# Reordering VectorE's work within a sequence of a fused attention and expert kernel

**Profile.** How to read it: one execution, slowest core, us unless ns; L and a number is a source line. 1 busy time by engine, 2 the same in 40 slices (tenths; PEclk the granted TensorE clock), 3 DMA queues, 4 the chain that set the end, 5 groups by cost and what they waited for, 6 DMA issues and landing times.

```text
span 2410.9 us, 39929 instructions
## 1 busy us (share of the span) xinstructions
PE 1987.1 (82%) x14653; PEld 1577.3 (65%) x14653; DVE 1490.8 (62%) x2803; ACT 1425.9 (59%) x2170; POOL 1014.2 (42%) x1195
## 2 busy tenths in 40 slices
PE   6788888887878788888888788898888885599898
PEld 5566666565656566666666666666665663499898
DVE  4657575756666666666665757575757577566565
ACT  6667475656566665666666657475766562244444
POOL 3434434343434434343434444444343443344344
PEclk9999899999999999999999999899999998699999
DMA  3000000000000000010100000000000002566464
GB/s 114 10 1 18 27 18 27 18 27 10 28 18 19 27 14 31 10 36 10 36 10 27 18 27 18 27 18 27 18 27 10 27 10 84 164 193 186 147 188 138
DMA packets 73665, 112.51 MB, mean 47 GB/s; under 512 B 9715, under 2 KB 52218, under 8 KB 73476
## 3 DMA queue, kind: packets, MB, share of 16 engines
q1 hardware_dynamic: 58468, 67.86, 9.8%
q0 software_dynamic: 15008, 42.10, 4.7%
HBM read 63.10 MB, written 48.65 MB: 46 GB/s over the span
## 4 chain that ended last, share of the span: by engine, by line
PE 52%; DVE 31%; ACT 11%; issue 4%; DMA 1%; another core or an unknown queue 0%; DVEq 0%; POOL 0%; SPq 0%; POOLq 0%; ACTq 0%
PE bank_o L1233 6%; PE ring L1212 6%; DVE q_lo L785 5%; PE ring L1191 5%; PE ring L1217 5%; DVE kT L780 4%; ACT prob L591 4%; PE ring L1139 3%; ACT prob L585 3%; PE ring L1140 3%; PE ring L1145 3%; PE ring L1198 2%; DVE norm L796 2%; ACT kT L598 2%; DVE stats L727 2%
## 5 line engine op out<-in xcount | busy, mean ns | idle before, releaser
L585 ACT ACTIVATE prob<-ring 128x1024 f32<-128x1024 f32 (+1 forms) x384 | 331.8, 880 | 538.2 <-PE ring L1217 533.2
L508 POOL TENSOR_SCALAR_AFFINE_SELECT prob<-prob 128x256 f32<-128x256 f32 x512 | 233.6, 472 | 884.8 <-ACT prob L591 883.9
L1212 PE MATMUL ring<-qT,kT 128*128 128x256 f32 (+3 forms) x1024 | 258.2, 357 | 185.0 <-DVE q_lo L785 133.9
L1212 PEld LDWEIGHTS ring<-qT,kT 128*128 128x128 f32 x1024 | 183.8, 206 | 270.9 <-DVE q_lo L785 133.8
L591 ACT ACTIVATE prob<-prob 128x1024 f32<-128x1024 f32 (+1 forms) x384 | 344.0, 913 | 5.3
L520 POOL TENSOR_TENSOR key_sum<-prob 128x768 f32<-128x768 f32 x128 | 235.2, 1838 | 223.2 <-PE bank_d L1247 211.4
L1233 PE MATMUL bank_o<-prob,v 128*32 128x512 f32 (+3 forms) x4096 | 304.8, 438 | 20.8 <-DVE oTh L808 8.3
L780 DVE TENSOR_TENSOR kT<-ring,kT 64x512 fp32r<-64x512 f32 x256 | 176.4, 689 | 227.4 <-ACT kT L598 224.2
L808 DVE CAST oTh<-weighed 128x512 fp32r<-128x512 f32 x128 | 65.3, 510 | 284.1 <-PE acc L1264 280.8
L1217 PE MATMUL ring<-q_lo,kT 128*128 128x256 f32 (+3 forms) x1024 | 239.1, 336 | 0.0
L1233 PEld LDWEIGHTS bank_o<-prob,v 128*32 128x32 f32 x4096 | 117.1, 110 | 181.0 <-issue 157.6
(11 more groups left out here) (224 smaller groups left out, 4835.5 us busy)
## 6 DMA issues: line engine op xcount, KB each, us to landing
xin<-first SPq DMA_DIRECT2D x71, 257.0 KB
xin<-second SPq DMA_DIRECT2D x71, 129.0 KB
xin<-base SPq DMA_DIRECT2D x71, 128.0 KB
x_next<-in_x SPq DMA_DIRECT2D x16, 512.0 KB, 4.6
x_res<-in_x SPq DMA_DIRECT2D x16, 512.0 KB, 5.1
raw_e<-in_w SPq DMA_DIRECT2D x4, 1024.0 KB, 6.6
first<-pad SPq DMA_DIRECT2D x9, 257.0 KB, 8.7
second<-pad SPq DMA_DIRECT2D x9, 129.0 KB, 7.7
```

The source lines that it names most:

```text
L508: last = nc.gpsimd.affine_select(out=diag, in_=diag, compare_op=ALU.is_ge, fill=0.0, base=0, pattern=[[0, 2], [1, P]], channel_multiplier=-1)
L585: nc.scalar.activation(probs[p % PROBS][u][:, :, :], slot[:, :, 0:UNIT_COLS[u]], ACT.Tanh, scale=SCALE / SOFTCLAMP).then_inc(act_emptied, 1)
L1212: pe.matmul(slot[:, h, to], kT[:, h, keys], qT[:, h, q], start=k == 0, stop=False)
```

**Starting point.**

| | before |
|---|---|
| time, median of 3 | 2403.27 us (2401.8 to 2406.9) |
| profiled execution: own time, span | 2412.61 us, 2410.9 us |
| PE busy | 1987.1 us (82%) |
| VectorE (DVE) busy | 1490.8 us (62%) |
| ScalarE (ACT) busy | 1425.9 us (59%) |
| GpSimd (POOL) busy | 1014.2 us (42%) |
| chain that ended last | PE 52%, DVE 31%, ACT 11%, issue 4% |
| from 400 to 520 us: PE, DVE, ACT busy; granted clock | 97.78, 73.84, 73.81 us of 120; 0.91 |

**Task.**

```python
# layer norm, causal attention with 16 heads of 64 and a soft clamp, residual
q, k, v = heads(layernorm(x) @ Wq.T), heads(... Wk.T), heads(... Wv.T)
sim = 50 * tanh((q @ k.T) * 64**-0.5 / 50)
attn = softmax(where(causal, sim, min))
x = x + merge(attn @ v) @ Wo.T
# layer norm, shared gelu layer plus the 2 best of 8 experts, residual
t = layernorm(x)
shared = gelu(t @ sw1 + sb1) @ sw2 + sb2
topk_p, topk_i = top_k(softmax(t @ gate_w + gate_b), 2)
routed = sum over the two chosen e of topk_p * (gelu(t @ w1[e] + b1[e]) @ w2[e] + b2[e])
x = x + routed + shared
```

**Change tried.** The order of VectorE's calls within a sequence changes. `split_values(i-1, 7)` moves from p = 1 to p = 2, behind `empty_qk` of that pass and behind the first layer norm of the next sequence; the other splits of values, except the one of pair 6 at p = 1, now all stand behind `empty_qk`. `add_attention` and `split_hidden` move ahead of `empty_qk` of p = 3 and p = 6. `choose` moves from p = 6 to p = 7, behind `empty_qk`. `empty_pos` and `place_tokens` move from p = 7 to p = 0 of the next sequence. In the ring the unit "pos" now follows "out", and TensorE runs `count_earlier` after the values of p = 7 instead of ahead of `shared_out`. GpSimd sends the rows of a sequence one pass later, first part first. No arithmetic changes.

```diff
--- before.py
+++ after.py
@@ -104,8 +104,8 @@
 UNIT_ORDER = (2, 0, 1)
 V_UNITS = {1: (0, 1, 2), 2: (3,)}
 
-FFN_UNITS = {4: ("turn2",), 5: ("gate", "hidden"), 7: ("pos", "out")}
-LATE_UNITS = {5: "logits"}
+FFN_UNITS = {4: ("turn2",), 5: ("gate", "hidden"), 7: ("out",)}
+LATE_UNITS = {5: "logits", 7: "pos"}
 LAST_UNITS = ["turn2", "gate", "logits", "hidden", "pos", "out"]
 RING = ring_plan()
 AT = {unit: n for n, unit in enumerate(RING)}
@@ -531,12 +531,12 @@
                 for p in range(PAIRS):
                     mask(i, p)
                     sum_keys(i, p)
-                    if p == 0 and i >= 2:
-                        send_second(i - 2)
                     if p == 1 and i >= 2:
                         send_first(i - 2)
+                    if p == 2 and i >= 2:
+                        send_second(i - 2)
+            send_first(NSEQ - 2)
             send_second(NSEQ - 2)
-            send_first(NSEQ - 2)
             pool.wait_ge(projected, NSEQ * PAIRS)
             clear_pad()
             pool.wait_ge(pad_ready, 3)
@@ -983,26 +983,44 @@
                     chunk = (i, p - 3) if p >= 3 else (i - 1, p + 5)
                     if p == 2 or chunk[0] < 0:
                         chunk = None
+                    if i >= 2 and p == 0:
+                        empty_pos(i - 2)
                     if i >= 1 and p == 6:
                         empty_logits(i - 1)
                     if i == 0 and p == 3:
                         dve.wait_ge(idle_padded, 16 * 3)
                     if chunk is not None:
                         weigh_values(*chunk)
-                        if chunk[1] % 2 == 0:
-                            split_values(*chunk)
+                    if p == 1 and i >= 1:
+                        split_values(*chunk)
+                    if p == 3 and i >= 1:
+                        add_attention(i - 1)
+                    if p == 6 and i >= 1:
+                        split_hidden(i - 1)
                     if p + 1 < PAIRS:
                         empty_qk(i, p + 1)
                     elif i + 1 < NSEQ:
                         empty_qk(i + 1, 0)
-                    if chunk is not None and chunk[1] % 2 == 1:
+                    if p == 4 and i >= 1:
+                        empty_turned2(i - 1)
+                    if p == 5 and i >= 1:
+                        empty_gate(i - 1)
+                    if p == 6 and i + 1 < NSEQ:
+                        empty_turned1(i + 1)
+                    if p == 7 and i >= 1:
+                        choose(i - 1)
+                        add_shared(i - 1)
+                    if chunk is not None and p != 1:
                         split_values(*chunk)
+                    if i >= 2 and p == 0:
+                        place_tokens(i - 2)
                     if i == 0 and p <= 1:
                         split_lo(3 + p)
                         if p == 1:
                             split_lo(5)
                     if p == 1 and i >= 1:
                         weigh_values(i - 1, PAIRS - 1)
+                    if p == 2 and i >= 1:
                         split_values(i - 1, PAIRS - 1)
                     if p == 1 and i + 1 < NSEQ:
                         dve.wait_ge(xnext_loaded, 16 * (i + 2))
@@ -1010,28 +1028,15 @@
                         layernorm_guess(1, i + 1)
                         layernorm_newton(1, i + 1)
                         layernorm_apply(1, i + 1, x_next, x_next, xn_ready)
-                    if p == 6 and i + 1 < NSEQ:
-                        empty_turned1(i + 1)
+                    if p == 3 and i >= 1:
+                        layernorm_guess(2, i - 1)
+                        layernorm_newton(2, i - 1)
+                        normalise_rows(i - 1)
                     if i == NSEQ - 1 and p in (4, 5, 6, 7):
                         prepare_bias(p - 4)
-                    if i >= 1:
-                        if p == 3:
-                            add_attention(i - 1)
-                            layernorm_guess(2, i - 1)
-                            layernorm_newton(2, i - 1)
-                            normalise_rows(i - 1)
-                        if p == 4:
-                            empty_turned2(i - 1)
-                        if p == 5:
-                            empty_gate(i - 1)
-                        if p == 6:
-                            choose(i - 1)
-                            split_hidden(i - 1)
-                        if p == 7:
-                            empty_pos(i - 1)
-                            add_shared(i - 1)
-                            place_tokens(i - 1)
-
+
+            empty_pos(NSEQ - 2)
+            place_tokens(NSEQ - 2)
             last_i = NSEQ - 1
             for c in range(PAIRS - 3, PAIRS):
                 weigh_values(last_i, c)
@@ -1322,8 +1327,8 @@
             turn1(0)
             pe.wait_ge(xn_hi, 1)
             project_qk(0, 0, (lo_split, 1), (lo_split, 2))
-            MIDDLE = {4: (turn2,), 5: (gate, hidden), 7: (count_earlier, shared_out)}
-            LATE = {5: turn_logits}
+            MIDDLE = {4: (turn2,), 5: (gate, hidden), 7: (shared_out,)}
+            LATE = {5: turn_logits, 7: count_earlier}
             for i in range(NSEQ):
                 for p in range(PAIRS):
                     for u in UNIT_ORDER:
```

**Forecast.** TensorE sets the pace in the first stage, with two large waits on VectorE's low part of q. 2403 - 235 (123 + 112) + 15 = 2183 us, set slightly higher at 2185 us, range 2140 to 2250 us.

**After the run.** Run time went down by 6.5%.

| | before | after |
|---|---|---|
| time, median | 2403.40 us | 2249.06 us (2243.76 to 2253.28) |
| ratio of after to before | | 0.9355, 95% interval 0.933 to 0.938 |
| span of the profiled execution | 2410.9 us | 2242.0 us |
| PE busy in it | 1987.1 us | 1976.0 us |
| the rest of the span, PE idle | 423.8 us | 266.0 us |

The kernel is 154 us faster (2403.40 - 2249.06). In the profiled executions the difference is 168.9 us, of which 157.8 us are idle time of TensorE and 11.1 us are busy time. The profiled execution of the kernel before took 2412.61 us, 9 us over its median, and that of the changed kernel 2243.76 us, 5 us under its own, so the 168.9 us are some 15 us too large, and the 11.1 us of busy time may be chance.

What follows compares the result with a forecast made beforehand.

Steps and rivals of the forecast that it cites:

- The first wait: Scores wait for q's low part, delayed in pass 2; moving pair 7's split gives back about 8.8 us in 14 sequences, 123 us.
- 15 us for new waits: Set against the gain: places in pass 0, later sends, four more microseconds of VectorE's work behind the last sequence; 15 us.
- The second wait: Shared output in pass 7 waits for q and k's slot; new ring order gains some 7.5 us in 15 sequences, 112 us.
- The strongest way to the other side: Later sends hold each sequence's residual add and second layer norm over 16 us, using the gain: about 2415 us; slower 0.04.
- the other limit that was feared: ScalarE's chain of copies may become the next limit; a reason to stay a little above 2183 us, at 2185 us.

**Why the prediction was right in direction and too large in size.**

**The main cause.** The kernel became 154 us faster because the split of pair 7 no longer stands in front of the first layer norm. That split needs a projection that TensorE runs late in pass 2; VectorE stood idle for 16.21 us in front of it, with the layer norm and the low parts of q and k behind it in its list, and then TensorE stood idle for 8.8 us until the low parts were there. Moving this one call, with nothing else changed, took 2404.8 us to 2259.98 us, 145 us. All the rest of the change adds only 11 us to that (2259.98 to 2249.06), because its own gain of about 100 us in pass 7 is nearly eaten by what else it brings. The parts do not add up: taken back out of the changed kernel, the call is worth 100 us (2349.33 us), and the rest without it 55 us.

**The forecast.** The prediction took 2403 us, subtracted 235 us for two waits of TensorE and added 15 us for new ones, 2185 us in a range from 2140 to 2250 us. The measured 2249.06 us lies 1 us inside the upper end. The waits that it named did go, 242.6 us of them; what it had wrong is how much would come back.

**The first wait (right in mechanism, too small in size).** The prediction put 8.8 us in each of 14 sequences, 123 us, on moving the split of pair 7. TensorE's wait was 123.4 us and it went to nothing where it had been, from 120 us on. The step alone gave 145 us, because the clock that TensorE is granted was at half behind each such wait: after every one of the fourteen waits of 8.8 us the first two score products took 0.79 or 0.80 us, and 0.51 us at 1011.08 us, at a granted clock of 1.00. In the kernel before, around the wait that ended at 936.01 us, in stretches of 4 us (us, PE, PEld, DVE, ACT and POOL busy, granted clock, DMA share, GB/s):

```profile
926.00:930.00 4.00, 1.22 (x24) 0.47 (x16) 3.73 (x13) 0.00 (x0) 2.59 (x2) 0.96 0.00 0
930.00:934.00 4.00, 0.00 (x0) 0.00 (x0) 3.78 (x11) 0.00 (x0) 1.20 (x2) 0.50 0.00 0
934.00:938.00 4.00, 1.99 (x7) 1.80 (x8) 3.92 (x4) 0.70 (x2) 0.00 (x0) 0.50 0.00 0
```

TensorE was idle from 927 to 936 us, the clock fell to 0.50 (1.2 of 2.4 GHz), and the first matmuls afterwards ran at that level. With the wait away, TensorE's busy time fell for the same work, by 26.9 us in the profiled executions and by some 19 us if the medians are taken (144.8 us less 125.8 us of idle time, an estimate). The Trainium skill, "TensorE: Matmul & The Clock Gate", section "What's actually happening", says that the array's clock has two levels and that "the default state is throttled, and activity releases the throttle"; the 0.50 after idle time and the 1.00 from 942 to 946 us, where TensorE was busy throughout, agree. The prediction mentioned the clock but gave it no term of its own, only as much as the 15 us for new waits.

**The second wait (mechanism shown, price of the cover off).** The prediction said that in the new ring order the shared output no longer waits for the slot of q and k, and that this would gain 7.5 us in each of 15 sequences, 112 us (the trace before has 14 such waits). The wait of 119.2 us did go. With the old order and the old place of the choice put back into the changed kernel, it took 2348.94 us, 100 us more. With only the choice of experts put back into pass 6 it took 2292.12 us, 43 us more, so the place of the choice carries part of the gain and the order, by subtraction, the other 57 us. The prediction took 5.9 us as the length of the shared output, but in the kernel before it ran behind the wait, at a granted clock of 0.50 and then 0.73; at 1.00 it takes 3.4 us (915.53 to 918.95 us). With the values behind it, 2.36 us, it covers 5.8 us and not 8.2 us of VectorE's low parts and choice, which take 6.4 us (915.56 to 921.99 us). What stays are three waits, 0.82 us for the choice, 0.84 us for the add of the shared output, on which the prediction put 1 us, and 0.59 us for the emptied counts, which it did not have: 2.25 us.

**The step that failed: 15 us for new waits.** TensorE's idle time fell by 157.8 us although waits of 242.6 us were gone, so 85 us came back where the prediction had 15 us. It named the placing of tokens in pass 0 as one of the small costs and did not follow it down VectorE's list. There the placing stands between the split of pair 5 and the reciprocal for pair 6, 3.36 us long, and the values of pair 7 wait for its product: 3.7 us in a sequence, 66.3 us in all with a few longer waits. With the placing moved to pass 1, behind the weighing of pair 7, where VectorE is idle afterwards anyway, that wait fell to 14.0 us and the kernel took 2180.71 us, 68 us less. This one queue position is as large as the whole distance between the measured 2249.06 us and the predicted 2185 us, 64 us. That 2180.71 us comes out so near is partly luck: even there TensorE's idle time fell by 209.3 us (423.8 to 214.5), so some 33 us had come back instead of 15 us, and its busy time fell by 20.4 us (1987.1 to 1966.7), some of it chance in the profiled execution before.

**A second new wait, cause open.** In the changed kernel TensorE's transposes of the second layer norm wait 38.8 us in the whole execution for its rows. In the kernel before it was 15.6 us, so 23 us of the 85 us came back here. With the split of pair 7 back in pass 1 this wait was 9.1 us, with that split alone moved 15.6 us, with pass 3 in its old order 40.4 us, and with the placing in pass 1 39.0 us. In the traces, small instructions of that layer norm are slow where the wait is large. Before, then after:

```profile
950.61 0.17 DVE L738 TENSOR_SCALAR var_eps<-mean_var 128x4 f32<-128x4 f32 x1
```

```profile
868.13 1.41 DVE L738 TENSOR_SCALAR var_eps<-mean_var 128x4 f32<-128x4 f32 x1
```

The slow one ends at 869.54 us, and a sum of keys on GpSimd at 869.51 us. No run took the sums away, so this is read from the traces and not shown.

**Why the placing takes 5.9 us.** In pass 7 of the kernel before it ran for 2.4 us (1010.10 to 1012.53 us), while GpSimd had no sums to make. In pass 0 it meets the sums of keys. Groups of VectorE from 120 to 1640 us, before, then after (count | busy us, mean ns | idle before):

```profile
L907 DVE TENSOR_TENSOR taken<-taken,totals_of 128x16 f32<-128x16 f32 x44 | 7.6, 174 | 1.1
L910 DVE COPY taken<-taken 128x16 f32<-128x16 f32 x11 | 1.9, 175 | 0.4
```

```profile
L907 DVE TENSOR_TENSOR taken<-taken,totals_of 128x16 f32<-128x16 f32 x52 | 34.2, 658 | 1.3
L910 DVE COPY taken<-taken 128x16 f32<-128x16 f32 x13 | 15.0, 1153 | 0.4
```

And GpSimd in the changed kernel at that time (start us, length us, [idle before]):

```profile
935.80 1.84 POOL L520 TENSOR_TENSOR key_sum<-prob 128x768 f32<-128x768 f32 x1
937.72 1.37 POOL L523 TENSOR_TENSOR key_sum<-key_sum,prob 128x512 f32<-128x512 f32 x1
```

Each slow instruction of VectorE ends about where one of GpSimd's ends: the adds of L907 at 937.68 us, the copy of L910 at 939.12 us. The Trainium skill, "SBUF — State Buffer", section "Who interferes with whom", says that VectorE and GpSimd share one pair of ports as an exclusive lock, that an instruction of VectorE with two SBUF inputs contends with a GpSimd instruction that reads SBUF, and that a copy can take the shared pair in its two-port mode, where whoever issues first keeps it for the whole instruction. The means that rose from 174 to 658 ns and from 175 to 1153 ns agree, and so do the low parts of q and k, with one input in PSUM, which kept 689 ns in both kernels. This is read from the traces and not from an experiment of its own. It lengthens the placing by 3.5 us, about as much as the wait of 3.7 us, so a placing of 2.4 us in pass 0 might have cost next to nothing; that was not run. What is shown is the place: with the placing in pass 1, where it is nearly as long (5.5 us), the wait of 3.7 us was gone. The busy time of VectorE rose by 66.5 us in the changed kernel (1490.8 to 1557.3) for the same work.

**The strongest way to the other side.** That the later sends to the expert lists would hold the residual add and the second layer norm by over 16 us in each sequence was not seen: the transposes wait 38.8 us in all for the normalised rows, and no wait for the sends is among TensorE's or VectorE's larger ones. The first part, for which the add waits, is still sent in pass 1; only the second moved, from pass 0 to pass 2. The copies of ScalarE, the other limit that was feared, did not pace TensorE directly: the largest group of its waits for ScalarE was 9.5 us in all, as before.

**What to carry to other kernels.**

In an engine that runs its list in order, look for a call that waits long for another engine and has unrelated work behind it; moving that one call behind the urgent work gave 145 us here when it was the only change. When calls are moved, follow each down the list to the next instruction that the bottleneck engine waits for: 5.9 us of work put in front of a reciprocal made the kernel 68 us slower than the same work one pass later. A length read from a stretch at half clock is not the length that will cover something once the idle time is gone.

**What was not expected of the hardware.**

A wait costs more than its length: taking 123.4 us of waiting away gave 145 us, and some 19 us of busy time of TensorE went with it (26.9 us in the profiled executions). A wait of 3.7 us sometimes had that effect and sometimes not. In the changed kernel the values behind such a wait took 2.36 us in five of 14 sequences, at 945.01 us with a granted clock of 1.00 (944 to 948 us), and 3.2 to 4.5 us in nine, here with the clock at 0.63:

```profile
1057.77 3.28 PE L1238 MATMUL bank_o<-prob,v 128*32 128x512 f32 x32 [3.75 <-DVE weighed L801]
```

```profile
1058.00:1062.00 4.00, 4.00 (x34) 1.86 (x27) 3.87 (x6) 0.00 (x0) 3.77 (x4) 0.63 0.02 4
```

And instructions of VectorE on 16 elements in a partition, 174 ns long in the kernel before, took up to 1766 ns beside GpSimd's sums. Work that is cheap in one place is not in another.
